# Attention scores as two 64-row products per head pair, in place of one 128-row product per head

### What is the reference?

```python
x = x + 0.5 * _L0_ffn_ref(_layernorm(x), ...)
x = x + _L0_attn_ref(_layernorm(x), Wq, Wk, Wv, Wo, bo)     # 16 heads of 64
x = x + 0.5 * _L0_ffn_ref(_layernorm(x), ...)
x = x + 0.5 * _L1_ffn_ref(_layernorm(x), ...)
x = x + _L1_attn_ref(_layernorm(x), ...)
x = x + 0.5 * _L1_ffn_ref(_layernorm(x), ...)

def _L0_attn_ref(x, Wq, Wk, Wv, Wo, bo):
    q, k, v = split_heads(x @ Wq), split_heads(x @ Wk), split_heads(x @ Wv)
    scores = einsum('bhid,bhjd->bhij', q / sqrt(64), k)
    attn = softmax(where(causal, -max, scores))
    return einsum('bhij,bhjd->bhid', attn, v).merge_heads() @ Wo + bo
```

### What was edited?

The combined weights are gone. Per pair of heads, one product with 128 columns of Wq gives the queries of both heads on rows 0 to 63 and 64 to 127, and one with Wk the keys. A step pair is the same query tile of the two heads: two score products of 64 rows each, on the two halves of the rows, into two banks, and then the two mask products. The transposes lag by five steps in place of three, and the ring has seven buffers in place of five. To make room in SBUF, the two key tables of the building of `table` use the space of `w_expert` and `w_keys_diag`, which are loaded in a block of their own behind the stage. The start multiplies Wq by its scale and no longer makes the combined weights.

```diff
-        RING = 5
-        LAG = 3
+        RING = 7
+        LAG = 5
...
+        later_a = w["expert"].rearrange("p c d -> p (c d)")
+        later_b = w["keys_diag"]
...
-                        nc.tensor.matmul(banks[QUERY], score_w[:, h % HEADS, :], xn_t[:, lane, :],
+                        pair = h % HEADS // 2
+                        weights = (query_w, key_w)[h % 2][:, pair * P:(pair + 1) * P]
+                        nc.tensor.matmul(banks[QUERY], weights, xn_t[:, lane, :],
                                          start=True, stop=True).then_inc(query_ready, 1)
...
-                        if s >= DEPTH:
-                            pe.wait_ge(exp_ready, s - DEPTH + 1)
-                        bank = banks[SCORES[s % DEPTH]]
-                        nc.tensor.matmul(bank[:, 0:width(s)], query_t[:, h % 2, i * P:(i + 1) * P],
-                                         key_t[:, lane, 0:width(s)], start=True, stop=False)
-                        nc.tensor.matmul(bank[:, i * P:(i + 1) * P], w["ident_bf"], w["causal_bf"],
-                                         start=False, stop=True).then_inc(scores_ready, 1)
+                        for k in range(2):
+                            if s + k >= DEPTH:
+                                pe.wait_ge(exp_ready, s + k - DEPTH + 1)
+                            half = slice(k * HEAD_DIM, (k + 1) * HEAD_DIM)
+                            nc.tensor.matmul(banks[SCORES[(s + k) % DEPTH]][:, 0:width(s)],
+                                             query_key_t[half, pair % 2, 0, i * P:(i + 1) * P],
+                                             query_key_t[half, pair % 2, 1, 0:width(s)], start=True,
+                                             stop=False)
+                        for k in range(2):
+                            nc.tensor.matmul(banks[SCORES[(s + k) % DEPTH]][:, i * P:(i + 1) * P],
+                                             w["ident_bf"], w["causal_bf"], start=False,
+                                             stop=True).then_inc(scores_ready, 1)
+                        nth = s // TILES + 2
+                        if s % TILES == 2 and nth * TILES < END:
...
-                            query(h + 1)
+                            query(nth)
                         follow(s)
-                        if s == END - 1:
+                        follow(s + 1)
...
-                        nc.scalar.copy(query_t[:, h % 2, :], banks[QUERY]).then_inc(query_kept, 1)
+                        nc.scalar.copy(query_key_t[:, h // 2 % 2, h % 2, :],
+                                       banks[QUERY]).then_inc(query_kept, 1)
...
+        loaded_late = ctx.enter_context(nc.semaphore("loaded_late"))
+        with nc.Block() as block:
+
+            @block.sync
+            def _(sp):
+                sp.dma_start(w["keys_diag"], ins["keys_diag"]).then_inc(loaded_late, 16)
+                sp.dma_start(w["expert"], ins["expert"].rearrange("(c p) d -> p c d", p=P))\
+                    .then_inc(loaded_late, 16)
+                sp.wait_ge(loaded_late, 2 * 16)
```

More of the change, by code:

```diff
@@ L515, in ffn0_stage, with attention_stage @@
         sequences([((0, SEQS - 2), (1, SEQS - 1)), ((1, SEQS - 1), None)])
-def attention_stage(nc, name, x_all, banks, w, score_w, query_key_w, value_w, value_cols, value_step,
-                    out_w, group, bias, keys=None):
+def attention_stage(nc, name, x_all, banks, w, query_w, key_w, value_w, out_w, bias, keys):
     with ExitStack() as ctx:
@@ L547, in attention_stage @@
         PROJECT_LAG = KEEP_LAG + 2
[L548 to L554, removed]
-        xn_t = sb("xn_t", [P, LANES, SEQ])
[L557 to L562, removed]
+        PAIR_STEPS = 2 * TILES
+        xn_t = sb("xn_t", [P, LANES, SEQ])
+        values = sb("values", [P, LANES, TILES, INNER])
         pieces = []
[L565 to L568, removed]
         for t in range(TILES):
-            for c in range(0, value_all, piece):
+            for c in range(0, INNER, BANK):
                 pieces.append(lambda lane, t=t, c=c: (
-                    xn_t[:, lane, t * P:(t + 1) * P], value_w[:, c:c + piece],
-                    values[:, lane, t, c:c + piece]))
+                    xn_t[:, lane, t * P:(t + 1) * P], value_w[:, c:c + BANK],
+                    values[:, lane, t, c:c + BANK]))
         xn = sb("xn", [P, TILES, DIM])
-        query_t = sb("query_t", [P, 2, SEQ])
+        query_key_t = sb("query_key_t", [P, 2, 2, SEQ])
         neg_max = sb("neg_max", [P, RING])
@@ L579, in attention_stage @@
         probs = sb("probs", [P, RING, SEQ])
-        HEAD_BLOCKS = 3 * (TILES - 1) + TILES
-        probs_t = sb("probs_t", [P, (kept * HEAD_BLOCKS + 2) * P])
+        PAIR_BLOCKS = TILES * (TILES + 1)
+        probs_t = sb("probs_t", [P, 2, PAIR_BLOCKS, P])
         OUTS = 2
@@ L588, in attention_stage @@
         PIECES = CUT * PK_HEADS
[L589 to L594, removed]
+        later_a = w["expert"].rearrange("p c d -> p (c d)")
+        later_b = w["keys_diag"]
+        keys_a = later_a[:, 0:PK_HEADS * KEYS].rearrange("p (h k) -> p h k", k=KEYS)
+        keys_b = later_a[:, PK_HEADS * KEYS:].rearrange("p (h k) -> p h k", k=KEYS)
+        key_sums = later_b[:, 0:SPAN * KEYS].rearrange("p (a k) -> p a k", k=KEYS)
+        part_of_row = sb("part_of_row", [P, 2])
+        key_part = sb("key_part", [P, SPAN, KEYS], BF16)
         keys_loaded = stage.sem("keys_loaded")
@@ L616, in attention_stage, with head_and_tile, turned_of, values_of @@
         y_used = stage.sem("y_used")
-        MOMENTS, NORM, TURN_X, FIRST_PIECE, PER_PIECE = 10, 13, 4 * TILES + 3, 5 * TILES + 3, TILES
+        MOMENTS, NORM, TURN_X, FIRST_PIECE, PER_PIECE = 10, 13, 4 * TILES + 5, 5 * TILES + 5, TILES
         ADD_Y = 12
         assert FIRST_PIECE + PER_PIECE * len(pieces) <= STEPS
-        def probs_block(h, j, i):
-            return (h % kept * HEAD_BLOCKS + 3 * j + i) * P
+        def head_and_tile(s):
+            pair, rest = divmod(s, PAIR_STEPS)
+            return 2 * pair + rest % 2, rest // 2
         def width(s):
-            return (s % TILES + 1) * P
+            return (s % PAIR_STEPS // 2 + 1) * P
+        def turned_of(h, i):
+            blocks = probs_t[:, h // 2 % 2, :, :]
+            if h % 2 == 0:
+                return blocks[:, (TILES + 1) * i:(TILES + 1) * i + i + 1, :]
+            return blocks[:, i + 1:(TILES + 1) * i + i + 2:TILES + 1, :]
+        def values_of(h, j):
+            blocks = probs_t[:, h // 2 % 2, :, :]
+            if h % 2 == 0:
+                return blocks[:, (TILES + 1) * j + j:(TILES + 1) * (TILES - 1) + j + 1:TILES + 1, :]
+            return blocks[:, (TILES + 1) * j + j + 1:(TILES + 1) * j + TILES + 1, :]
         def group_behind(s, lag):
-            n, rest = divmod(s - lag + 1, group * TILES)
+            n, rest = divmod(s - lag + 1, PAIR_STEPS)
             return n - 1 if rest == 0 and n >= 1 else None
@@ L698, in add_projection @@
                     def add_projection(of, behinds):
-                        dve.wait_ge(y_ready, (behinds + 1) * groups)
+                        dve.wait_ge(y_ready, (behinds + 1) * PAIRS)
                         for t in range(TILES):
@@ L702, in add_projection @@
                             last = nc.vector.tensor_tensor(x, banks[Y][:, t * P:(t + 1) * P], x, ALU.add)
-                            if bias is None and t == TILES - 1:
+                            chain.did(last)
+                        chain.wait()
+                        for t in range(TILES):
+                            x = tokens(of, t)
+                            last = nc.vector.tensor_tensor(x, x, bias, ALU.add)
+                            if t == TILES - 1:
                                 last.then_inc(y_used, 1)
@@ L706, in add_projection @@
                                 chain.did(last)
[L707 to L715, removed]
                     def prepare(of, aheads, s):
@@ L736, in _ @@
                 def _(sp):
-                    if not keys:
-                        return
                     sp.dma_start(keys_a[:], keys[0]).then_inc(keys_loaded, 16)
@@ L773, in table_piece @@
                             key_part[:].rearrange("p a b -> p (a b)"), ALU.add))
[L775 to L785, removed]
-                    for step, ahead, behind, aheads, behinds, s in each_step():
[L788 to L792, removed]
+                    for step, ahead, behind, aheads, behinds, s in each_step():
                         if ahead is not None and s == MOMENTS:
                             norm.gpsimd(nc, pool, aheads + 1)
-                        if keys and step is not None and step % (END // PIECES) == END // PIECES - 1:
+                        if step is not None and step % (END // PIECES) == END // PIECES - 1:
                             table_piece(step // (END // PIECES))
@@ L812, in turn @@
                             pe.wait_ge(turned_kept, s - 1)
-                        for j in range(s % TILES + 1):
```

(135 more changed lines are left out.)

### Where does the old version spend its time?

The page is one execution under the profiler, slowest core; times in us unless marked ns, Lnnn a source line. Parts: engine busy times, 40 slices in busy tenths (PEclk is TensorE's granted clock), DMA queues, the critical chain, the costliest instruction groups (busy, mean ns, idle before and its releaser), DMA issues. The chain is left out here.

```text
span 5399.1 us, 78929 instructions
## 1 busy us (share of the span) xinstructions
PE 4655.3 (86%) x26284; PEld 1789.5 (33%) x26548; DVE 3428.1 (63%) x11708; ACT 3552.8 (66%) x5403; POOL 2567.5 (48%) x1706
## 2 busy tenths in 40 slices
PE   5889999997858888888988799999588888889887
PEld 3545555554522222222222144444222222222221
DVE  4756666665666766676767733333577766767677
ACT  2246666663229888888988733333298888889887
POOL 1143345541118558656856410000185586567564
PEclk9989999998979999999999978878699999999999
DMA  2000000000000000000000000000000000000000
GB/s 56 0 5 1 1 1 1 1 1 1 0 1 1 1 1 1 1 1 1 1 1 1 1 1 1 1 1 1 1 1 1 1 1 1 1 1 1 1 1 16
DMA packets 19121, 15.45 MB, mean 3 GB/s; under 512 B 6864, under 2 KB 17040, under 8 KB 18704
## 3 DMA queue, kind: packets, MB, share of 16 engines
q1 hardware_dynamic: 14160, 7.45, 0.5%
q10 hardware_dynamic: 4544, 2.73, 0.2%
HBM read 8.08 MB, written 2.10 MB: 2 GB/s over the span
## 5 line engine op out<-in xcount | busy, mean ns | idle before, releaser
L1852 ACT ACTIVATE peer_a_weight<-psum 128x1024 f32<-128x1024 f32 x1024 | 993.5, 1033 | 129.6 <-PE psum L1721 124.2
L1852 ACT ACTIVATE peer_b_weight<-psum 128x1024 f32<-128x1024 f32 x1024 | 993.6, 1033 | 128.0 <-PE psum L1721 122.6
L1608 DVE SCALAR_TENSOR_TENSOR peer_a_weight<-psum,peer_a_weight 128x1024 f32<-128x1024 f32 x574 | 688.9, 1218 | 389.6 <-ACT peer_a_weight L1852 387.5
L1608 DVE SCALAR_TENSOR_TENSOR peer_b_weight<-psum,peer_b_weight 128x1024 f32<-128x1024 f32 x574 | 688.8, 1218 | 388.5 <-ACT peer_b_weight L1852 386.3
L1721 PE MATMUL psum<-peer_a_split_t,table 128*128 128x512 bf16 x1923 | 565.9, 390 | 119.8 <-DVE peer_a_weight L1608 56.5
L1721 PE MATMUL psum<-peer_b_split_t,table 128*128 128x512 bf16 x1923 | 567.2, 390 | 117.9 <-DVE peer_b_weight L1608 54.9
L1686 POOL TENSOR_SCALAR peer_b_mask<-peer_b_weight 128x1024 bf16<-128x1024 f32 x184 | 509.2, 2768 | 167.4 <-ACT peer_b_weight L1852 157.3
L1686 POOL TENSOR_SCALAR peer_a_mask<-peer_a_weight 128x1024 bf16<-128x1024 f32 x184 | 509.2, 2767 | 167.3 <-ACT peer_a_weight L1852 157.2
L1743 PE MATMUL psum<-peer_a_weight,w_expert 128*32 128x512 f32 x4096 | 549.6, 612 | 10.0 <-DVE peer_a_weight L1608 9.3
L1743 PE MATMUL psum<-peer_b_weight,w_expert 128*32 128x512 f32 x4096 | 548.8, 611 | 10.0 <-DVE peer_b_weight L1608 9.3
L944 ACT ACTIVATE att_probs<-psum,att_neg_max 128x128 f32<-128x128 f32 (+3 forms) x512 | 270.9, 529 | 331.0 <-DVE att_neg_max L690 330.3
(11 more groups left out here) (390 smaller groups left out, 7408.7 us busy)
## 6 DMA issues: line engine op xcount, KB each, us to landing
out<-x_all SPq DMA_DIRECT2D x1, 2048.0 KB, 8.7
w_V<-in_V ACTq DMA_DIRECT2D x1, 512.0 KB, 9.0
w_att_Wv<-in_att_Wv ACTq DMA_DIRECT2D x1, 512.0 KB, 7.5
w_K<-in_K SPq DMA_DIRECT2D x1, 512.0 KB, 7.2
w_keys_diag<-in_keys_diag ACTq DMA_DIRECT2D x1, 512.0 KB, 7.8
w_att_Wo<-in_att_Wo SPq DMA_DIRECT2D x1, 512.0 KB, 10.5
wq_t<-in_att_Wq_t ACTq DMA_DIRECT2D x1, 512.0 KB, 10.4
w_expert<-in_expert SPq DMA_DIRECT2D x1, 512.0 KB, 8.7
```

Source lines behind the costliest of these rows:

```text
L1608: nc.vector.scalar_tensor_tensor(e, pair_banks(s), 0.0, e, ALU.is_ge, ALU.mult).then_inc(dve_weight, 1)
L1852: nc.scalar.activation(weight[:, p % RING, :, :], pair_banks(p), ACT.Exp).then_inc(ready, 1)
```

### How fast was the old version?

| | before |
| --- | --- |
| median of three runs | 5422.38 us |
| profiled execution | 5401.13 us (span 5399.1 us) |
| TensorE busy over the span | 4655.3 us (86%) |
| VectorE, ScalarE, GpSimd busy | 3428.1, 3552.8, 2567.5 us |
| granted TensorE clock, mean | 0.934 |
| score products of the attention stage, first to last start | 316.7 to 1251.3 us |
| load of `w_expert`, 512 KB, issue to landing | 8.7 us |

### What did the forecast say?

TensorE was taken as the limit of the attention stage. From 5422 us, 140 us of score products came off and 20 us of stalls were added, with late load and shorter start cancelling: 5302 us, range 5255 to 5360 us.

### What happened to the run time?

New time over old: 0.996, so close to no change.

The changed kernel takes 5405.88 us (median of 8 runs, 5386.14 to 5409.94) against 5422.27 us before (8 runs): a ratio of 0.996, 95% interval 0.9942 to 0.9977. That is 16 us less, where 120 us less were forecast, and outside the range of 5255 to 5360 us.

A forecast was written before the change was run, and what follows sets the result against it.

The forecast's parts named there:

- TensorE sets the pace: Attention stage: TensorE, busy 245.73 of 250 us, is the limit; VectorE and ScalarE, some 73% busy, don't take over.
- The stalls: Attention stage: score banks claimed in twos, second product waiting for an earlier exp, cost 20 us over 256 step pairs.
- The score products: Attention stage: two 64-row products overlap, so a head pair takes 2.5 us, 2.2 us less; 140 us saved in all.
- eight exposed weight loads: Score products of a head pair: two exposed loads per tile raise the time from about 2.35 to about 2.5 us.
- the other products: Attention stage: transposes, masks, outputs and projection stay as they are; query and key products gain or lose nothing.
- Start and late load: Outside the attention stage: tables loaded late cost about 12 us; the shorter start and dropped weight products give back about as much.

### Why was the prediction wrong?

**The main cause.** The change moved ScalarE's copy of the next pair's key product behind the exp of the pair's last tile, so TensorE ran dry at nearly every head pair. In the kernel before, a head's query was copied behind the exp of its third tile, one tile ahead of need. With one line changed, so that the copies of the next query and key run one step earlier and the key's stands ahead of the last exp, the changed kernel takes 5338.2 us in place of 5405.9, a ratio to before of 0.9875 in place of 0.996, and the stretch between its first and last score product falls from 906.6 to 849.6 us. With the query's copy made one tile later in the kernel before, that stretch rises from 934.7 to 1178.4 us. The Trainium skill, "Perfetto Trace Analysis", Tensor Engine Instruction, states that VectorE and ScalarE work strictly first in, first out. The traces agree: the key product had started at 813.00 us with a record of 1.08 us, and its copy ran at 815.68, right behind that exp.

**TensorE sets the pace: right.** The forecast took TensorE for the limit of the attention stage. With both waits for ScalarE's copies all but removed, it idles 12.6 of 830.9 us, and the stage is 103.8 us shorter than in the kernel before.

**The stalls: the step that failed most.** The forecast put them on the three score banks, claimed in twos, and took 20 us. Idle time rose by 60 us, and the banks were not the cause: 43.1 us were waits for the key copy and 26.7 us waits of the output products for the copy of the last transposes, and no wait of TensorE for an exp shows. The second wait is one of distance: two steps' transposes are now issued together, and the output product follows a pair's last transposes before ScalarE has copied them. With the output products issued one step later the wait is gone (24.0 us with the early key copy alone). With the early key copy, the later output products and the addition of the projection kept away from the normalisation, the kernel takes 5312.5 us (ratio 0.981), and waits for the exp are 4.9 us. That issuing two steps' transposes together is what makes the second wait is read from the order of the code; it was not tried by itself. The forecast looked at busy shares (ScalarE some 73%) and not at where each copy stands in its queue.

**The score products: right mechanism, wrong size.** The forecast was that two 64-row products run side by side, for 2.5 us of score products per head pair and 140 us saved; measured were 196.4 us for 64 pairs, or 3.07 us per pair, and 107 us saved. Two heads do run side by side: against 512 keys they take 1.06 us together, where one 64-row product alone takes as long (1.06 us, median), and with the two heads' products kept apart the stage takes 183 us more. But each stay in 64 rows, from the first half-row product to the next product on all rows, costs about 0.16 us more than one 128-row product, and a pair has four: as means over the stretch, with the key copy moved and a mean granted clock of 1.00, two heads take 0.43 us for 128 keys and 1.08 for 512, where one head took 0.27 and 0.92 before. That extra was counted as 0.15 us for the whole pair, for eight exposed weight loads; that is 0.02 us each, while the record of such a load is 0.19 us long in the kernel before. The price was read from the later stage, where three heads took 0.97 us, but there the next products also use 32 rows, and no change to 128 rows falls at that edge. The Trainium skill, "TensorEngine Tiling (Array Packing)", Key Properties, states that a change of the tiling mode drains TensorE; the trace agrees: with score and mask product of one head after the other, one 64-row product against 128 keys takes 0.42 us by itself, so the extra comes with each stay, with one product in it or two. The product ahead of a stay pays as well: a last transpose ahead of a score product takes 0.20 us from start to start, where it took 0.11 before (medians).

**Put at nothing: the other products.** The forecast held transposes, masks, outputs and projection unchanged; TensorE's mask products and its other products together took 18.5 us more. About 11 us of it went with the granted clock, 0.98 in the stretch in place of 1.00: with the key copy moved, at 1.00, they take 7 us more than before. The rest fits the edges of the stays: 162 of them follow a transpose or a value product, which then takes 0.09 us longer, some 15 us by estimate, and the mask products, now issued in twos, take 7 us less. In the changed kernel, busy time by half microsecond (the number third from the right is the granted clock) shows one fall of the clock:

```profile
798.50:799.00 0.50, 0.00 (x0) 0.00 (x0) 0.46 (x3) 0.21 (x1) 0.50 (x1) 1.00 0.00 0
...
800.00:800.50 0.50, 0.40 (x4) 0.40 (x4) 0.00 (x0) 0.33 (x2) 0.50 (x1) 0.50 0.00 0
...
806.00:806.50 0.50, 0.50 (x3) 0.30 (x2) 0.50 (x2) 0.00 (x0) 0.40 (x2) 0.50 0.00 0
...
807.00:807.50 0.50, 0.50 (x6) 0.33 (x6) 0.47 (x3) 0.50 (x2) 0.50 (x1) 1.00 0.00 0
```

TensorE had idled for 2 us for the key copy, and then worked at 1.2 GHz for some 7 us. With the copy moved, the mean clock in the stretch is 1.00.

**Start and late load: nearly right.** The shorter start was forecast to give back what the tables loaded behind the stage cost, about 12 us each. The first stage's first gate product starts 10.3 us earlier (36.1 in place of 46.4 us), of which 5.1 us are left at the first score product; from the last score product to the next stage's first gate product it takes 8.5 us more (27.0 in place of 18.5).

The miss on the stage adds up: 120 us were forecast and 28 came. Of the 92 us, 33 are the score products, 40 the idle time beyond the 20 that were forecast, and 19 the other products.

### What carries over to other kernels?

When a product gets a new place in the order of work, follow its copy out of PSUM too: what stands ahead of that copy in the copying engine's queue, and what that work in turn waits for, decides whether the next block can start. A small share of busy time on that engine (63% here) doesn't protect against it. Price half-row products by a whole stay, with the change of rows at both edges (0.16 us in the stay and 0.09 us in the product ahead of it here), from a neighbourhood that changes rows as the new code does.

### What did the runs show that was not expected?

- A stay in 64 rows costs some 0.16 us of TensorE over a 128-row product, with one product in it or with two side by side: 256 stays make about 41 us, without what the product ahead of a stay loses.
- Moving one copy by one step on an engine that is 61% busy cost the kernel before 244 us in the stage (934.7 to 1178.4 us): 185 us of idle time, and 59 us of busy time at a lower clock.
- The four additions of the bias take 0.90 us on VectorE at every place in the changed kernel, and 2.08 us in six of the sequences once they stand one step later. In all seven traces, each single addition or normalisation of the attention stage that takes more than 0.9 us ends 0.08 to 0.15 us behind the end of a GpSimd operation with two inputs, from the building of `table`. So VectorE seems to have waited for GpSimd; no run moved the operations of GpSimd to show it. The first addition at 546.13 us, with the output products one step later, ran to 547.20, and this operation of GpSimd to 547.05:

```profile
545.89 1.16 POOL L749 TENSOR_TENSOR w_keys_diag<-w_keys_diag,att_key_part 128x512 f32<-128x512 f32 x1
```
